# One norm for two, a reordered rotary tail, a split sign product, a drain over four banks, and unused TensorE products

## What was changed

The latents are normalised once instead of twice, with the variance v of the first norm turned into v(1 + eps) + eps^2 under the root. Context rows are loaded ahead of the first query weights, and the context is transposed and evacuated between the first and the second group of queries. The splitting of `wk` group 1 and of the `wv` half 1 moves ahead of the loop. The last rotary step is weighed after four steps of the output projection; the denominators of sequence 1 are made in two parts, of which the second takes the last two blocks of probabilities by eight small products instead of by GpSimd's sums, and VectorE's loop over k starts after two steps fewer. The sign product of sequence 1 is cut into two halves with a score step between them; the scores of the masked attention start before the norm of sequence 1 is transposed. In the last 6 steps the transposes of blocks 2 and 3 go to score banks 2 and 3. TensorE gets products whose results nobody reads: three of 128 x 512 on a cleared tile at the very start, and, by the code, four calls of `idle(1)` in the fill of the masked attention.

```diff
             sp.dma_start(vecs[:], I["vecs"]).then_inc(s["vecs_in"], 16)
+            load_ctx(0)
             load_wq(0)
             load_wq(1)
-            load_ctx(0)
             load_wq(2)
             load_wq(3)
...
             step = Chain(dve, s["x_step"])
-            for t in range(2):
-                src = resid if t == 0 else normed
-                for b in range(NB):
-                    step(dve.bn_stats(xst[:, b, :], src[:, b, :]))
-                for b in range(NB):
-                    step(dve.bn_aggr(xmv[:, t, b, :], xst[:, b, :]))
-                dve.tensor_scalar(xva[:], xmv[:, t, :, 1], EPS, None, ALU.add).then_inc(s["x_var"], 1)
-                dve.wait_ge(s["x_std"], t + 1)
-                step(dve.reciprocal(xrs[:, t, :], xsd[:]))
-                for b in range(NB):
-                    ins = dve.tensor_scalar(normed[:, b, :], src[:, b, :], xmv[:, t, b, 0:1], xrs[:, t, b:b + 1],
-                                            ALU.subtract, ALU.mult)
-                    if t == 0:
-                        step(ins)
-                    else:
-                        ins.then_inc(s["x_ln"], 1)
+            for b in range(NB):
+                step(dve.bn_stats(xst[:, b, :], resid[:, b, :]))
+            for b in range(NB):
+                step(dve.bn_aggr(xmv[:, b, :], xst[:, b, :]))
+            dve.tensor_scalar(xva[:], xmv[:, :, 1], 1.0 + EPS, EPS * EPS, ALU.mult, ALU.add).then_inc(s["x_var"], 1)
+            dve.wait_ge(s["x_std"], 1)
+            step(dve.reciprocal(xrs[:], xsd[:]))
+            for b in range(NB):
+                dve.tensor_scalar(normed[:, b, :], resid[:, b, :], xmv[:, b, 0:1], xrs[:, b:b + 1],
+                                  ALU.subtract, ALU.mult).then_inc(s["x_ln"], 1)
...
             spread(dve, 1)
+            low_k(0)
             center(dve, 1)
-            low_k(0)
+            low_k(1)
+            low_v(2)
+            low_v(3)
             for t in range(NT + 1):
                 n, g = t // 4, t % 4
                 if t < NT:
                     turn(t)
                 if t >= 1:
                     clip(t - 1)
-                if t == 0:
-                    low_k(1)
-                    low_v(2)
-                    low_v(3)
...
                                           ALU.mult).then_inc(s["normalised"], 1)
-            dve.wait_ge(s["weighed"], NT)
             for k in range(8):
+                if k % 4 == 0:
+                    dve.wait_ge(s["weighed"], NT - 2 if k == 0 else NT)
                 cols = slice((k % 4) * P, (k % 4) * P + P)
                 dve.wait_ge(s["den_mm"], 2 + k // 4 + 1)
                 dve.reciprocal(den[:, k // 4, cols], u_ps[:, 2 + k // 4, cols]).then_inc(s["recip"], 1)
                 dve.wait_ge(s["recip"], 2 + k + 1)
                 dve.tensor_tensor(attn_T[:, k, P:2 * P], o_ps[:, k // 4, cols], den[:, k // 4, cols],
                                   ALU.mult).then_inc(s["normalised"], 1)
-                if k == 3:
+                if k == 4:
                     add(0)
                     dve.wait_ge(s["added"], 1)
                     dve.bn_stats(ln_stats[:, 0, :], resid[:, 0, :]).then_inc(ln_s["ln_step"], 1)
-                elif k == 4:
+                elif k == 5:
                     dve.wait_ge(ln_s["ln_step"], 1)
                     dve.bn_aggr(ln_mv[:, 0, :], ln_stats[:, 0, :]).then_inc(ln_s["ln_step"], 1)
...
 
+            act.wait_ge(s["x_var"], 1)
+            act.activation(xsd[:], xva[:], ACT.Sqrt).then_inc(s["x_std"], 1)
             act.wait_ge(s["vecs_in"], 16)
-            for t in range(2):
-                act.wait_ge(s["x_var"], t + 1)
-                act.activation(xsd[:], xva[:], ACT.Sqrt).then_inc(s["x_std"], 1)
             for k in range(KD):
                 act.wait_ge(s["xT"], k // 2 + 1)
                 act.activation(normed_T[:, k, :], k_ps[:, k // 2, (k % 2) * TOK:(k % 2 + 1) * TOK], ACT.Identity,
                                bias=lat_b[:, k:k + 1], scale=lat_g[:, k:k + 1]).then_inc(s["xT_out"], 1)
             root(act, 0)
             queries(0)
-            queries(1)
             for k in range(KD):
                 context(0, k, k)
+            queries(1)
             high_v(0)
...
             high_k(1)
+            high_v(2)
+            high_v(3)
             for t in range(NT + 1):
                 n, g, v = t // 4, t % 4, t // 2
                 if t < NT and t % 2 == 0:
...
                             context(n + 1, 2 * (t % 4 // 2) + kk, kk)
-                if t == 0:
-                    high_v(2)
-                    high_v(3)
                 if t == 1:
...
-                for j in range(4):
+                for j in range(4 if t < NT - 1 else 2):
...
 
+            pool.memset(part[:], 0.0).then_inc(s["idle_set"], 1)
             for k in range(KD):
                 split(0, k)
...
 
-                pe.wait_ge(s["summed"], 64 * (b + 1))
                 by_pair = summed.rearrange("p (a r) t -> p a r t", r=2)
                 for u in range(2):
+                    pe.wait_ge(s["summed"], 64 if b == 0 else 4 * (NT - 2) if u == 0 else 4 * (NT - 1) + 2)
+                    rest = b == 1 and u == 1
                     for r in range(2):
                         ins = pe.matmul(u_ps[64 * r:64 * r + 64, 2 + u, :], ones[:], by_pair[:, 4 * u:4 * u + 4, r, :],
-                                        start=True, stop=True, tile_position=(0, 64 * r))
+                                        start=True, stop=not rest, tile_position=(0, 64 * r), skip_group_check=True)
+                    if rest:
+                        for j in (2, 3):
+                            for i in range(4):
+                                r, col = i % 2, (2 + i // 2) * P
+                                ins = pe.matmul(u_ps[64 * r:64 * r + 64, 3, col:col + P], ones[:],
+                                                prob[:, (NT - 1) % 2, i, j * P:(j + 1) * P], start=False,
+                                                stop=(j == 3), tile_position=(0, 64 * r), skip_group_check=True)
                     ins.then_inc(s["den_mm"], 1)
 
...
 
+            pe.wait_ge(s["idle_set"], 1)
+            for _ in range(3):
+                pe.matmul(u_ps[:, 3, :], part[:, 0, 0:P], part[:, 1, :], start=True, stop=True)
             pe.wait_ge(consts_in, 48)
             pe.wait_ge(s["x_ln"], NB)
...
             queries(0)
-            queries(1)
             for k in range(KD):
                 transposes(0, k, k)
+            queries(1)
             queries(2)
             queries(3)
-            for t in range(NT + 2):
+            for t in range(NT + 1):
                 if t < NT and t % 2 == 0:
                     v = t // 2
...
             pe.wait_ge(s["wo_in"], 16)
-            project_out(0, range(5))
+            project_out(0, range(4))
+            weigh(NT - 1)
             pe.wait_ge(s["exped"], 4 * NT)
             denominators(1)
-            project_out(0, range(5, 8))
+            project_out(0, range(4, 8))
...
             return n // 4, (n % 4) * P
+
+        def late(q):
+
+            return q + LAG > NST
+
+        def turned_at(q, a):
+
+            return s_ps[:, a, :] if late(q) and a >= 2 else t_ps[:, a % 2, :]
...
 
-            def signs(j, b):
+            def signs(j, b, ks):
                 pe.wait_ge(s["T_out"], j + 1)
                 pe.wait_ge(s["signed"], 1)
-                for k in range(KD):
+                for k in ks:
                     ins = pe.matmul(bk[b][:, 1, :], normed_T[:, k, b * P:(b + 1) * P], sgn_w[:, k, :],
                                     start=(k == 0), stop=(k == KD - 1))
-                ins.then_inc(s["sg_y"], 1)
+                    if k == KD - 1:
+                        ins.then_inc(s["sg_y"], 1)
 
             def scores(t):
...
 
+            def idle(n):
+                for _ in range(n):
+                    pe.matmul(t_ps[:, 0, :], ident[:], env["causal"][:], start=True, stop=True)
+
             def wait_out(q, a):
                 if (q, a) in dve_at:
...
                     pe.wait_ge(x["exped"], 8 * n + (4 if c < 2 else 8))
-                if a >= 2:
+                if late(q) and late(q - 1):
+                    wait_out(q - 1, a)
+                elif late(q) and a >= 2:
+                    pe.wait_ge(x["masked"], 4 * NST)
+                elif a >= 2:
                     wait_out(q, a - 2)
                 elif q >= 1:
                     wait_out(q - 1, a + 2)
                 for k in range(4):
-                    ins = pe.transpose(t_ps[:, a % 2, k * P:(k + 1) * P],
+                    ins = pe.transpose(turned_at(q, a)[:, k * P:(k + 1) * P],
                                        x_sc[:, n % 2, a, (4 * c + k) * P:(4 * c + k + 1) * P], ident[:])
                 ins.then_inc(x["pT"], 1)
...
             weigh_values(1)
-            signs(2, 0)
+            signs(2, 0, range(KD))
             project_values(1)
             turn_norm(3, 0, 3)
-            turn_norm(4, 1, 3)
```

(30 more changed lines are left out.)

## What the kernel has to compute

```python
x = x + L0_xattn(_layernorm(x), ctx, ...)     # starts with a layer norm of its own, then rotary keys, 16 heads, clip, softmax
x = x + L0_attn(_layernorm(x), ...)           # causal self-attention over 128 tokens, 16 heads
x = x + L0_ffn(_layernorm(x), weight)         # x @ sign(weight).T
x = x + L1_xattn(_layernorm(x), ctx, ctx, mask, wo_w, wo_b)   # masked attention on the raw context, relu(ctx @ wo.T + b)
x = x + L1_attn(_layernorm(x), ...)
x = x + L1_ffn(_layernorm(x), ...)            # 8 experts, top 2 routed

def _layernorm(x, axis=-1, eps=1e-05):
    m = jnp.mean(x, axis=axis, keepdims=True)
    v = jnp.var(x, axis=axis, keepdims=True)
    return (x - m) / jnp.sqrt(v + eps)
def layer_norm(x, g, b):                      # the first step of L0_xattn, on latents and on context
    mu = jnp.mean(x, axis=-1, keepdims=True)
    var = jnp.mean(jnp.square(x - mu), axis=-1, keepdims=True)
    return (x - mu) * jax.lax.rsqrt(var + EPS) * g + b
```

## The kernel as it stood

| | |
|---|---|
| time, median of 3 (range) | 1258.99 us (1256.88 to 1259.62) |
| profiled execution, own time | 1257.47 us |
| its span | 1255.7 us |
| mean granted TensorE clock | 0.978 |
| PE busy | 1200.1 us (96%) |
| DVE busy | 682.8 us (54%) |
| ACT busy | 532.6 us (42%) |
| POOL busy | 218.2 us (17%) |

### One profiled run, no edit

How to read it: one execution, slowest core, us unless ns; L and a number is a source line. 1 busy time by engine, 2 the same in 40 slices (tenths; PEclk the granted TensorE clock), 3 DMA queues, 4 the chain that set the end, 5 groups by cost and what they waited for, 6 DMA issues and landing times. The chain is left out here.

```text
span 1255.7 us, 23001 instructions
## 1 busy us (share of the span) xinstructions
PE 1200.1 (96%) x9682; PEld 960.7 (77%) x9682; DVE 682.8 (54%) x1218; ACT 532.6 (42%) x898; POOL 218.2 (17%) x179
## 2 busy tenths in 40 slices
PE   5889999999999999999799999898999999999998
PEld 4678888888788888864446766674889999999997
DVE  3545454545474533446668884223765666655663
ACT  3343333333332322213339997142645454454541
POOL 1133344444333443360000000010000000000000
PEclk9999999999999999999969999899899999999999
DMA  7110101010100010235222324300454445544440
GB/s 286 31 72 18 34 30 36 18 34 18 35 18 2 26 68 2 103 108 201 100 106 98 136 102 169 135 1 1 168 199 170 175 194 200 197 169 173 196 168 18
DMA packets 28158, 126.02 MB, mean 100 GB/s; under 512 B 2715, under 2 KB 2971, under 8 KB 17572
## 3 DMA queue, kind: packets, MB, share of 16 engines
q1 hardware_dynamic: 28068, 124.74, 26.6%
HBM read 124.20 MB, written 0.52 MB: 99 GB/s over the span
## 5 line engine op out<-in xcount | busy, mean ns | idle before, releaser
L574 POOL TENSOR_TENSOR norm_both<-norm_both,prob 128x512 f32<-128x512 f32 x120 | 157.5, 1313 | 149.2 <-DVE prob L358 141.6
L57 PE MATMUL mo_h_ps<-mo_x_hi,mo_w_hi 128*128 128x256 f32 x512 | 146.6, 286 | 2.1 <-DVE mo_x_lo L1771 2.1
L59 PE MATMUL mo_h_ps<-mo_x_hi,mo_w_lo 128*128 128x256 f32 x512 | 146.4, 286 | 0.0
L58 PE MATMUL mo_h_ps<-mo_x_lo,mo_w_hi 128*128 128x256 f32 x512 | 146.4, 286 | 0.0
L501 ACT ACTIVATE prob<-u_ps 128x512 f32<-128x512 f32 x128 | 66.1, 605 | 178.8 <-PE u_ps L675 178.8
L341 DVE TENSOR_TENSOR turned<-k_ps,tabs 128x512 f32<-128x512 f32 x32 | 22.1, 690 | 200.3 <-PE k_ps L59 200.3
L1725 DVE TENSOR_TENSOR mo_w_lo<-w_raw,mo_w_hi 128x2048 fp32r<-128x2048 f32 x32 | 73.3, 2292 | 73.7 <-ACT mo_w_hi L1674 73.7
L57 PE MATMUL k_ps<-ctx_hi,wk_hi 128*128 128x512 f32 x256 | 105.0, 410 | 3.7 <-DVE wk_lo L329 3.7
L57 PE MATMUL u_ps<-wv_hi,ctx_hi 128*128 128x512 f32 x256 | 103.0, 402 | 4.5 <-ACT prob L501 3.2
L57 PEld LDWEIGHTS mo_h_ps<-mo_x_hi,mo_w_hi 128*128 128x128 f32 x512 | 99.8, 195 | 3.7 <-DVE mo_x_lo L1771 2.5
L59 PE MATMUL k_ps<-ctx_hi,wk_lo 128*128 128x512 f32 x256 | 101.9, 398 | 0.0
(11 more groups left out here) (259 smaller groups left out, 2315.3 us busy)
## 6 DMA issues: line engine op xcount, KB each, us to landing
w_raw<-in_w SPq DMA_DIRECT2D x64, 1024.0 KB, 5.9
ctx_raw<-in_ctx_rows SPq DMA_DIRECT2D x8, 1024.0 KB, 5.6
x_k<-in_ctx_T SPq DMA_DIRECT2D x8, 1024.0 KB, 7.0
x_val<-in_ctx_heads SPq DMA_DIRECT2D x8, 1024.0 KB, 4.9
tabs<-in_rot_tabs SPq DMA_DIRECT2D x8, 512.0 KB, 4.1
vals<-in_wq_rows SPq DMA_DIRECT2D x4, 512.0 KB, 6.5
ctx_raw<-in_wo SPq DMA_DIRECT2D x1, 2048.0 KB, 9.5
x_mask<-in_mask SPq DMA_DIRECT2D x2, 1024.0 KB, 9.4
```

What stands on the lines that cost most here:

```text
L57: pe.matmul(out, w_hi, x_hi, start=start, stop=False)
L58: pe.matmul(out, w_hi, x_lo, start=False, stop=False)
L59: return pe.matmul(out, w_lo, x_hi, start=False, stop=stop)
L574: ins = pool.tensor_tensor(to, to, src, ALU.add)
```

## A guess before measuring

Bound by dependent chains where TensorE waits or runs at half clock, not by one engine. Opening 10, rotary tail 4.5, fill 8 and drain 1.5 make 24, less 1 for overlaps: 1236 us, range 1228 to 1245.

## On the chip

New time over old: 0.9745, so faster.

The changed kernel takes 1226.27 us (median of 4 runs, 1224.32 to 1227.51) against 1258.03 us for the kernel before in the same call: a ratio of 0.9745, 95% interval 0.9727 to 0.9764, or 31.8 us less. The forecast was 1236 us, 23 us under the 1258.99 us then on hand, with a range from 1228 to 1245. The profiled execution is the fastest of the four (1224.32 us, 2 us under the median), with a span of 1222.2 us and a mean granted clock of 0.991 (0.978 before).

What follows compares the result with a forecast made beforehand.

Steps and rivals of the forecast that it cites:

- The opening: Start of the rotary attention: one norm, earlier context, unused products and earlier weight splitting together save 10 us.
- The early split: Opening, 40 to 60 us: earlier low parts of wk and wv win back most of 3.7 us idle, 4 with clock.
- The norm: Opening: without the second norm at 9.41 us, the transposes at 13.10 move forward by about 3.7 us.
- The three products: Very start: three unused products may spare some slow first matmuls, allowed 1.5 us.
- The rotary tail: End of rotary attention: earlier last weighing and TensorE sums start the denominator chain about 4.5 us earlier, its length kept.
- The fill: Start of masked attention: halved sign product, earlier scores and fewer slow score steps bring first exponentials about 8 us sooner.
- The drain: End of masked attention: six steps lose the 0.25 us wait before the second transposes and some evacuation latency, 1.5 us.
- The deduction of 1 us for overlap: Whole kernel: 1 us is taken off the summed gain of 24 us for overlaps between the terms.
- The way to a slower kernel: Steady stage: clock stays at 0.57 for 50 us, costing 38 us, about 1274 us; slower by over 0.2%: chance 0.02.
- none of its terms needs the clock: Whole forecast: the terms rest on waits that the trace shows, and work without any gain in clock.

## Looking back

### Why the forecast had the direction right and the gain too small

The kernel became faster by 31.8 us because several waits on the path were shortened or taken away, and nearly all of each was passed on. The main cause is the opening of the rotary attention: with its changes alone the kernel took 1243.49 us against 1256.04 us, 12.6 us less, and in the trace of the full change it was worth 16.2 us. The rest is the rotary tail (5.3 us), the fill of the masked attention (9.4) and its drain (3.5), by the traces. The forecast was too small mainly because it priced a wait by TensorE's idle time in the window it had read. It left out what else hung on the wait: a table load on ScalarE, and the stretch at half clock that followed the idle time.

**The opening, forecast at 10 us, measured at 13 to 16. This is the step that failed most.** The forecast gave about 5 us for the norm and the earlier context, 1.5 for the three unused products and 4 for the earlier splitting of weights; that makes 10.5, and it entered 10.
- The early split was priced at 4 us by TensorE's idle time from 40 to 60 us (3.7 us), and by nothing behind it. From the first value product to the first exponential, where it acts, the changed kernel gained 7.9 us, and with the late split put back it took 7.1 us more. The wait of 3.72 us for `wk_lo`, the low part of the second group of key weights, was seen. After it TensorE started eight products 0.43 us apart instead of 0.23 (granted clock 0.50 from 59 to 61 us), which cost 1.5 us; the forecast had 0.3 for the clock. Not seen was that the late low part of the value weights held up the DMA of the last key weights. ScalarE waited 13.58 us for these and only then loaded its table of the exponential, from 67.57 to 68.85 us, when the first scores were done at 66.37. That cost 2.5 us, and it stands in the window from 60 to 80 us, where TensorE was busy for 16.76 of 20 us. In the changed kernel the table load stands at 43.83 us, where nobody waits.
- The Trainium skill, "ScalarE: Activation LUTs", section "What ACT_TABLE_LOAD costs", gives 1283 ns for the load and 2.66 us with a drain. The trace agrees on the load (1.28 us); from the last activation before it (ending at 67.55 us) to the first behind it (68.86) only 1.3 us pass here, so the load alone is what counted.
- The norm was given 3.7 us. The transposes behind it moved by 5.1 us, as the square root's table is now loaded at 2.49 us, before the variance is there, instead of at 6.52 behind it: with the second norm put back they came at 11.81 us, 3.8 later than in the changed kernel but still 1.3 earlier than the 13.10 of before. The queries moved by 4.8 us; they wait 2.50 us for their weights, but of that only 0.9 can count, as ScalarE was busy until 10.64 us with what they read. With the second norm put back the kernel took 6.7 us more, of which 3.4 is the later start of the queries and 1.8 their slower clock, which the kernel with the opening alone also showed. The order of context and queries was not undone alone; that the value products no longer wait 1.27 us rests on the two traces.
- The three products were given 1.5 us; without them the value products came 1.4 us later. In the opening that size was right; in the medians the kernel took 2.9 us more, with a lower clock in the fill of the profiled run.

**The rotary tail, forecast at 4.5 us by an earlier start of the chain behind the denominators, gave 5.3.** VectorE's wait for the denominators ended 21.5 us earlier than before, 5.3 more than the lead that the tail started with, and the chain behind kept its length (13.8 us up to the start of the causal self-attention). The projections that stood between the last weighing and the denominators took 4.5 us, from 552.80 to 557.29, and they are out of the way now. The forecast named GpSimd's sums beside them, but these ended at 554.58 and held nothing up. What it had not counted: the last weighing starts 1.0 us later in its stage, and what follows it starts 1.8 us after it instead of 3.6, as it no longer runs behind an idle time of 2.54 us at a lowered clock (1.97 us covered instead of 3.63). So 4.5 + 1.8 - 1.0 makes the 5.3. No kernel was run that undoes the tail alone; this rests on the two traces.

**The fill, forecast at 8 us, gave 9.4 in the profiled run.** The forecast took the sign product in halves, earlier scores and fewer slow score steps. The mechanism was right: the wait of 4.58 us for the whole sign product is gone and the first maximum over four score steps comes 6.9 us earlier, counted from the start of the causal self-attention. The remaining 2.5 us come behind the first maximum. They were gone when the four products were left out and the clock was low, so they are put down to the granted clock, of which the forecast counted only some. Without them the kernel took 3.1 us more and the granted clock went to 0.50 for 10 us. But four other kernels that have the products also show a lowered clock there in their traces, so 9.4 is the size in a good execution and about 8 in the mean of the five.

**The drain, forecast at 1.5 us, gave 3.5.** The forecast took six times the 0.25 us that TensorE was idle ahead of a step's last eight transposes, and put "a little evacuation latency" beside it at nothing. But from the first of a step's sixteen transposes to the last it took 2.53 us with two banks and takes 1.97 with four, and a whole step fell from 3.47 to 2.91 us. With two banks in the drain the kernel took 3.1 us more. The price is the difference of two step lengths (0.56 us, six times); the idle time shows less than half of it.

**The deduction of 1 us for overlap** was wrong: with the opening alone the lead was 13.7 us at the first exponential and 13.6 us at the end of the masked attention. In the kernel before, TensorE was busy throughout from 80 to 530 us, and again in every 10 us from 660 to 760 us, so no wait was there to swallow a lead.

**The way to a slower kernel**, a clock that stays low in the steady stage, did not come: the windows from 630 to 660 us show 1.00. Against the profiled execution every term was too small, by 0.8 to 6 us, and the time fell below the range. The forecast also said that none of its terms needs the clock; the 1.5 us of the early split, the 1.8 us of the tail and, as far as the traces tell, the 2.5 us of the fill came with it.

### What to carry to other kernels

Price a wait by what hangs behind it on other engines too: a buffer freed late delays a DMA, the DMA delays an activation, and that moves a table load onto the path. Read the windows behind a wait as well as its own, for more idle time and for a lowered clock (2.5 and 1.5 us here, behind a wait of 3.72). For a loop that is paced by handovers, compare the length of a whole step with the sum of its busy times instead of summing the idle brackets. Where dependent work leaves TensorE idle, a few products that nobody reads can be worth their time through the clock (3.1 us for four here, by medians that are sure to some 2 us), but the gain varies from one execution to the next.

### What the runs showed of the hardware

- Unused products do not bring the clock up reliably. Six kernels have the same three products ahead. In four of them (the changed kernel, and those with the late split, two banks in the drain, or no products in the fill) the first sixteen query products took 3.69 to 3.72 us; in the kernel with the opening alone they took 5.41 us and in that with the second norm 5.56 us, no less than the 5.14 us without the products. In the fill the clock stayed at 1.00 in one of five profiled kernels that have the four products there; in the other four it fell for a stretch, to 0.66 to 0.80 in the lowest window of 5 us. The Trainium skill, "TensorE: Matmul & The Clock Gate", section "What's actually happening", says that the monitor runs free of the kernel's start, so that the number of slow products varies from run to run. The spread here agrees with that, though it is between different kernels.
- The granted clock of the profile can read 1.00 in the first windows even where the products run slowly: the eight transposes of the kernel before took 1.94 us at 13.10 us, and 1.07 us after the change, both in windows with 1.00. At the very start the durations tell more than the column.
- Half the clock did not double a score step. Without the products in the fill, two score steps at a granted clock of 0.50 to 0.73 covered 6.79 us, 3.4 a step, where the changed kernel at 1.00 needs 2.9 (618.24 to 621.18). One step's products alone take 1.14 us at 1.00, and VectorE needs 2.5 us for the four score banks of each step either way.
